# A language-model tower on one core: the rounds of the last scan chunk, the tail and the front put in another order

## Chip, cores and metric

One core of one Trainium2 chip. The metric is the device time of one execution in microseconds (us).

## What is computed

For 2 sequences of 1024 tokens: an embedding (a table, and spectra of the token frames, interpolated), a layer norm, a bidirectional Mamba block whose result is added, then a linear layer (a weight with a LoRA product added to it), causal attention with rotary positions, and an MLP whose values are rounded to narrow formats. Cut to what the change touches:

```python
def _layernorm(x, axis=-1, eps=1e-05):
    m = jnp.mean(x, axis=axis, keepdims=True)
    v = jnp.var(x, axis=axis, keepdims=True)
    return (x - m) / jnp.sqrt(v + eps)
...
oe = te * cos + to * sin
oo = -te * sin + to * cos
```

Each part works on the norm of the running sum `resid` (2048 tokens x 256), and is added to it. The Mamba scan is `h = dA_t * h + dBu_t` over 512 channels with 16 states each, forward and backward.

## The kernel before, in words

Five engines run a program each (`block.sync`, `gpsimd`, `tensor`, `scalar`, `vector`), in strict order of their own list, and meet in semaphores. There is no planner: the order of work is written by hand. The 2048 tokens are 16 tiles of 128, in 4 groups of 4 tiles; two groups are a sequence.

**Front.** Groups 0 to 3 are embedded into PSUM (`embed`, two banks each), get statistics on VectorE (`tile_stats`, `mean_var`), a square root on ScalarE (`deviation`, line 1148), a reciprocal (`invert_std`, line 1562) and a norm (`make_norm`) on VectorE. The norm is transposed on TensorE (`transpose_group`) and copied to `normT` by ScalarE (`copy_group`, line 1181). Beside it, `resid` gets the embedding plus its norm: `find_coefs` (line 1573, VectorE) makes gain and shift, `add_norm` applies them, on ScalarE for groups 0, 1 and 3 and on VectorE for group 2. The first chunk's u is projected with one tap (`project_first_u`), tapped by ScalarE (`tap_first_u`), convolved on VectorE (`convolve_first_u`, three ops for each of four blocks), and goes through silu (`silu_first_u`). `project_x` makes the low part, `copy_low` (line 1214) copies and stores it, `project_dt`, `soft_exp`, `soft_log` and `finish_dt` (line 1631) make dt. ScalarE's functions need a table; `preload_act_table_set` and `exp_tables` load one.

**Scan.** 8 chunks `c` of 512 tokens, each of 32 units `i` (16 states for each of two pairs of channel blocks). A unit: GpSimd's `drive` (line 576) multiplies the input; ScalarE's `decays` (line 1243) writes two exponentials to PSUM, in banks 2 to 5, and waits for the unit two before; VectorE's `scan` (line 1637, two ops) runs the recurrence; the weighing with C is VectorE's `weigh` (line 1653) or, for 11 of 32 units (`ON_POOL`), GpSimd's `weigh_here`; TensorE's `reduce_state` (line 787) adds it up in banks 0 and 1, `take_y` (line 1661) takes it out and gates it. `drive` waits for the reduction seven units before. SyncE loads one row of B and one of C for each unit. On every engine a function `side(c, i)` is called behind unit `i` and holds the other work, in banks 6 and 7 (`SIDE_A`, `SIDE_B`). In chunks 0 to 6 this is the next chunk's projection; in chunk 7, which has no next one, it is the early tail:

**Early tail.** `PLAN` lists the rounds: lin 0, lin 1, qkv 0, qkv 1 (the first four, `EARLY`, are begun in chunk 7), lin 3, lin 2, qkv 3, attention 0, qkv 2, attention 1, MLP 0 to 3. An early round is: statistics (`early_stats`), deviation (`early_deviation`), reciprocal (`early_rstd`), norm (`make_early_norm`, ScalarE), two transposes (`transpose_early`), a copy (`copy_norm`, line 1316) to `xT`, and the product. A linear round's product (`token_major`) is added by `add_lin` (line 1698). A qkv round's q and k products (`project_qk`, line 833) are copied to `qk_raw` by `copy_qk` (line 1323), v by `copy_v`. Before, all but k and v of qkv 1 is made in chunk 7.

**Tail.** Behind the last unit, TensorE's list stands at lines 1040 to 1063, ScalarE's at 1464 to 1478, VectorE's at 1808 to 1823: the output product of chunk 7 (`transpose_gated`, `copy_gated`, `out_project`, `add_out`), k and v of qkv 1, the rotary turns of q and k of groups 0 and 1 (`turn_raw`, line 1799, four VectorE ops each for q and k) whose sums GpSimd makes (`add_rope`), and rounds 4 to 7 with the norm made on VectorE (`tail_normalise`, line 1764) and the linear bias added by GpSimd (`add_bias`, line 604). A loop over `REST` follows: qkv 3, whose turns VectorE takes straight from PSUM (line 1836), then attention 0, and so on. The first attention scores (line 1012) wait for these turns:

```python
pe.wait_ge(xt_copied, 2 * r)
pe.wait_ge(rope_mul, 8 * (g_ + 3))
pe.wait_ge(v_copied, 2 * (g_ + 3))
pe.wait_ge(rope_add, 8 * (g_ + 1))
attend_scores(QT * g_)
```

## Time and profile before

| | |
|---|---|
| median of 3 runs | 1175.97 us (1175.51 to 1175.99) |
| the profiled execution, its own time | 1176.03 us |
| its span in the trace | 1174.2 us |
| busy share of the span | TensorE 84%, VectorE 84%, GpSimd 77%, ScalarE 56% |
| chunk 7 of the scan | 849.93 to 963.09 us |
| tail up to the first scores | 963.09 to 1005.45 us |

Times are from the span's start. In the rows PE is TensorE's matmul, DVE VectorE, ACT ScalarE, POOL GpSimd. A row of a timeline is: start, duration, engine, line and operation, out<-in, xcount, and in brackets the idle time ahead of it with what ended it. A row of several instructions (x4) has the time from the first's start to the last's end; neighbouring rows may overlap by about 0.1, as one instruction starts in the tail of another. A row of windows is: the stretch, its length, busy time (and count) of PE, weight load, DVE, ACT and POOL, PEclk (the granted TensorE clock, 1.00 is 2.4 GHz), DMA share, GB/s. The chain of waits goes back from the end, at each step to what released it.

### The profile page before, as it was taken

Reading aid. Unit: us, or ns where it says so; the run is one execution under the profiler, and the core shown is the slowest. Engines: PE = TensorE matmul, PEld = TensorE weight load, DVE = VectorE, ACT = ScalarE, POOL = GpSimd, SP = SyncE. Lnnn points to the kernel's source line nnn. Section 1 sums busy time; section 2 is a strip of 40 time slices with the busy share of each in tenths; the row PEclk is TensorE's granted clock in tenths of the full one; section 3 lists DMA queues with packets and bytes.
Section 4 is the critical chain, followed back from the end, with each engine's and each line's share of the span. In section 5 each row is a group of like instructions: output and inputs, shape, how many; then the busy total and the mean of one; then the engine's idle time right before and its main releaser. Section 6 shows DMA issues by size and latency. Waiting matters only on the chain.

```text
span 1174.2 us, 13230 instructions
## 1 busy us (share of the span) xinstructions
PE 988.9 (84%) x4436; PEld 664.7 (57%) x4436; DVE 981.1 (84%) x1099; ACT 658.7 (56%) x1098; POOL 899.7 (77%) x419
## 2 busy tenths in 40 slices
PE   7879968986997699779977997799676588989998
PEld 5355546554755565556556655655464466666554
DVE  5888999899989998998999899989999998634131
ACT  3875764566467545765665466558664752323332
POOL 4589899889969997998899989988999767210000
PEclk8879878987997699779968987898789799999999
DMA  9234444444435444354454443443574411000011
GB/s 267 91 112 169 134 161 156 145 145 151 163 117 173 155 158 143 128 162 143 146 160 156 162 151 134 157 158 131 164 249 154 135 63 37 1 0 1 1 37 36
DMA packets 86032, 149.83 MB, mean 128 GB/s; under 512 B 12017, under 2 KB 17991, under 8 KB 85673
## 3 DMA queue, kind: packets, MB, share of 16 engines
q1 hardware_dynamic: 85132, 148.38, 38.6%
q8 instruction: 35, 0.57, 0.2%
q10 hardware_dynamic: 832, 0.60, 0.2%
q14 instruction: 33, 0.27, 0.1%
HBM read 146.33 MB, written 2.62 MB: 127 GB/s over the span
## 4 chain that ended last, share of the span: by engine, by line
PE 51%; DVE 21%; ACT 10%; issue 9%; POOL 5%; DMA 3%; SPq 0%; POOLq 0%; DVEq 0%; ACTq 0%
PE psum L726 16%; PE psum L795 11%; DVE psum L1651 10%; PE psum L1107 5%; DVE state L1658 4%; PE psum L771 4%; DVE state L1651 3%; PE psum L1036 3%; ACT psum L1260 3%; DMA b_bc<-bc_scratch 3%; POOL state L582 3%; PE psum L1012 3%; POOL state L601 2%; PE psum L734 2%; PE psum L828 1%
## 5 line engine op out<-in xcount | busy, mean ns | idle before, releaser
L582 POOL TENSOR_TENSOR state<-dtu,b_bc 128x1024 f32<-128x1024 f32 x255 | 594.3, 2358 | 14.0 <-PE psum L795 14.0
L795 PE MATMUL psum<-ident,state 128*128 128x128 f32 x2048 | 317.2, 314 | 149.9 <-DVE state L1658 131.6
L1260 ACT ACTIVATE psum<-dt,a_neg 128x512 f32<-128x512 f32 x512 | 332.2, 682 | 156.7 <-DVE state L1658 116.9
L795 PEld LDWEIGHTS psum<-ident,state 128*128 128x128 f32 x2048 | 279.0, 163 | 244.9 <-DVE state L1658 123.8
L601 POOL TENSOR_TENSOR state<-state,c_bc 128x1024 f32<-128x1024 f32 x88 | 207.4, 2357 | 50.8 <-issue 19.8
L1651 DVE TENSOR_TENSOR_SCAN psum<-psum,carry,state 128x512 f32<-128x512 f32 x168 | 205.9, 1272 | 9.3 <-ACT psum L1260 9.3
L1651 DVE TENSOR_TENSOR_SCAN psum<-psum,state 128x512 f32<-128x512 f32 x168 | 195.8, 1211 | 19.3 <-ACT psum L1260 16.6
L1658 DVE TENSOR_TENSOR state<-psum,c_bc 128x1024 f32<-128x1024 f32 x168 | 205.6, 1224 | 5.2
L726 PE MATMUL psum<-normT,fold_w 128*128 128x512 f32 x448 | 201.4, 592 | 0.0
L726 PEld LDWEIGHTS psum<-normT,fold_w 128*128 128x128 f32 x448 | 80.6, 190 | 81.1 <-issue 81.1
L1651 DVE TENSOR_TENSOR_SCAN state<-psum,carry,state 128x512 f32<-128x512 f32 x88 | 107.7, 1266 | 3.4 <-ACT psum L1260 3.4
L1651 DVE TENSOR_TENSOR_SCAN state<-psum,state 128x512 f32<-128x512 f32 x88 | 102.5, 1206 | 0.9 <-POOL state L582 0.9
L734 PE MATMUL psum<-z_w,normT 128*128 128x512 f32 x128 | 70.8, 685 | 0.0
L1256 ACT COPY carry<-psum 128x2 f32<-128x2 f32 x84 | 13.1, 156 | 89.9 <-DVE state L1658 89.7
L771 PE MATMUL psum<-out_w,dtu 128*128 128x256 f32 x256 | 58.6, 382 | 4.7 <-ACT dtu L1241 4.7
L1107 PE MATMUL psum<-xT,w 128*128 128x512 f32 x128 | 55.7, 593 | 0.8 <-ACT xT L1321 0.8
L771 PEld LDWEIGHTS psum<-out_w,dtu 128*128 128x128 f32 x256 | 47.4, 190 | 12.4 <-ACT dtu L1241 6.6
L1859 DVE TENSOR_TENSOR mlp_q<-psum,b_q 128x512 f16<-128x512 f32 x8 | 5.5, 692 | 52.8 <-PE psum L828 52.8
L755 PE MATMUL psum<-low,row_w 49*128 49x512 f32 x64 | 45.8, 852 | 1.8 <-DVE dt L1634 1.1
L1212 ACT ACT_TABLE_LOAD x34 | 43.6, 1283 | 0.6
L1107 PEld LDWEIGHTS psum<-xT,w 128*128 128x128 f32 x128 | 24.0, 190 | 29.8 <-issue 28.2
L617 POOL TENSOR_TENSOR qT<-rope 128x512 f32<-128x512 f32 x4 | 5.1, 1269 | 46.1 <-DVE rope L1836 46.1
(150 smaller groups left out, 1111.0 us busy)
## 6 DMA issues: line engine op xcount, KB each, us to landing
b_bc<-bc_scratch SPq DMA_DIRECT2D x256, 256.0 KB, 3.6
c_bc<-bc_scratch SPq DMA_DIRECT2D x256, 256.0 KB, 3.6
w<-in_w SPq DMA_DIRECT2D x2, 1024.0 KB, 7.0
out<-resid SPq DMA_DIRECT2D x8, 256.0 KB, 2.2
conv_bc<-in_f_conv_w SPq DMA_DIRECT2D x1, 1024.0 KB, 9.1
conv_bc<-in_b_conv_w SPq DMA_DIRECT2D x1, 1024.0 KB, 9.2
proj_w<-in_proj_w SPq DMA_DIRECT2D x1, 654.5 KB, 5.4
ids<-in_ids SPq DMA_DIRECT2D x2, 256.0 KB, 5.8
```

The lines of the kernel that those rows point to most:

```text
L582: pool.tensor_tensor(state[:, n % RING, :, :], dtu_s[slot_of(c)][:, 2 * pair:2 * pair + 2, :], b_bc[:, r, :].unsqueeze(1).to_broadcast([P, ...
L601: pool.tensor_tensor(h, h, c_bc[:, r, :].unsqueeze(1).to_broadcast([P, 2, CHUNK]), ALU.mult).then_inc(pool_weighed, 1)
L726: mm = pe.matmul(dst, fold_w[:, d, k, tap, m * P:(m + 1) * P], normT[:, k, off:off + CHUNK], start=(tap == 0 and k == 0), stop=(tap == TAP ...
L734: mm = pe.matmul(dst, normT[:, k, off:off + P], z_w[:, d, k, :], start=(k == 0), stop=(k == KD - 1))
L755: mm = pe.matmul(dst, row_w[0:LOW + 1, d, m * P:(m + 1) * P], low[0:LOW + 1, :], start=True, stop=True)
L771: mm = pe.matmul(dst[:, t * DM:(t + 1) * DM], dtu_s[slot_of(c)][:, m, tb * P:(tb + 1) * P], out_w[:, d, m, :], start=(m == 0), stop=(m == ...
L795: mm = pe.matmul(y_block(t, m2), state[:, n % RING, m2, t * P:(t + 1) * P], ident[:, :], is_transpose=True, start=(opens and t % 2 == 0 an ...
L1107: mm = pe.matmul(bank[2 + n % 4], w1[:, k, m * P:(m + 1) * P], x_[:, k, :], start=(k == 0), stop=(k == KD - 1))
L1212: act.preload_act_table_set("natural_log_exp_and_others")
L1260: act.activation(banks[:, m2, :], dt_s[slot_of(c)][:, m, :], ACT.Exp, scale=a_neg[:, d, q, m:m + 1]).then_inc(decay_ready, 1)
L1651: dve.tensor_tensor_scan(to, a, h, start, ALU.mult, ALU.add).then_inc(scanned, 1)
L1658: dve.tensor_tensor(state[:, n % RING, :, :], slot_banks(n), c_bc[:, r, :].unsqueeze(1).to_broadcast([P, 2, CHUNK]), ALU.mult).then_inc(we ...
```

## The change

Front: the coefficients of groups 0, 1 and 3 move from VectorE to ScalarE; the reciprocal root of groups 2 and 3 is made on ScalarE with Ln and Exp in place of Sqrt and VectorE's reciprocal; the addition of group 1 moves to VectorE, behind the convolutions; ScalarE's taps and silus are gathered, and one table load fewer stands there (in unit 3 of chunk 0 two fewer); TensorE embeds group 2 ahead of the low product. Chunk 7: lin 0's product directly behind its transposes, group 1's transposes behind that, later rounds two units sooner, k of qkv 1 at unit 29. Tail: k is gone, the two v halves and the deviation of round 5 stand elsewhere, the turns of group 1 one step later, and the norm of round 7 ahead of the last turn.

```diff
+        minus_mean = sb("minus_mean", [P, GROUPS, GRP])
...
+        mean_flipped = sem("mean_flipped")
...
+            pe.wait_ge(banks01_used, 1)
+            embed(2, range(GRP))
...
-            project_x(0, (0,))
+            project_x(0)
...
-            pe.wait_ge(banks01_used, 1)
-            embed(2, range(GRP))
-            project_x(0, (1,))
-            project_x(0, (2,))
-            project_x(0, (3,))
...
-                    if i == 9:
+                    if i in (9, 10):
...
-                        transpose_early(1, 0, SIDE_A)
-                        transpose_early(1, 1, SIDE_B)
+                        token_major((SIDE_A, SIDE_B), xT[:, 0], lin_w, KD, lin_done, (i - 9,))
                     if i in (11, 12):
+                        pe.wait_ge(lin_added, i - 10)
+                        transpose_early(1, i - 11, (SIDE_A, SIDE_B)[i - 11])
+                    if i in (14, 15):
...
-                        token_major((SIDE_A, SIDE_B), xT[:, 0], lin_w, KD, lin_done, (i - 11,))
-                    if i in (14, 15):
-                        pe.wait_ge(lin_added, i - 13)
...
-                    if i == 19:
+                    if i == 17:
...
-                    if i == 20:
+                    if i == 18:
...
-                    if i == 23:
+                    if i == 21:
...
-                    if i == 25:
+                    if i == 23:
...
-                    if i == 27:
+                    if i == 25:
...
-                    if i == 29:
+                    if i == 27:
...
+                    if i == 29:
+                        pe.wait_ge(qk_copied, 6)
+                        project_qk(xT[:, 1], wk, (SIDE_A, SIDE_B))
...
-            pe.wait_ge(qk_copied, 6)
+            pe.wait_ge(qk_copied, 8)
...
-            project_qk(xT[:, 1], wk, bank[2:4])
+            token_major(bank[4:6], xT[:, 1], wv, KD, v_done, (0,))
...
-            token_major(bank[4:6], xT[:, 1], wv, KD, v_done, (0,))
...
-            token_major(bank[4:6], xT[:, 1], wv, KD, v_done, (1,))
-            pe.wait_ge(qk_copied, 8)
...
+            token_major(bank[4:6], xT[:, 1], wv, KD, v_done, (1,))
...
+            def rstd_by_log(i):
+                act.wait_ge(norm_step, NORM_STEPS * (i + 1))
+                act.activation(std[:, i, 1, :], meanvar[:, i, :, 1], ACT.Ln, scale=1.0 + EPS, bias=eps[:, 1:2])
+                act.activation(std[:, i, 0, :], meanvar[:, i, :, 1], ACT.Ln, bias=eps[:, 0:1]).then_inc(std_ready, 1)
+                act.wait_ge(std_ready, i + 1)
+                act.activation(rstd[:, i, :, :], std[:, i, :, :], ACT.Exp, scale=-0.5).then_inc(rstd_ready, 1)
+            def flip_mean(i, count):
+                act.mul(minus_mean[:, i, :], meanvar[:, i, :, 0], -1.0).then_inc(mean_flipped, 1)
+                act.wait_ge(mean_flipped, count)
+            def find_coefs(i):
+                act.wait_ge(rstd_ready, i + 1)
+                act.activation(gain[:, i, :], rstd[:, i, 0, :], ACT.Identity, bias=1.0)
+                for p in range(GRP):
+                    ins = act.activation(shift[:, i, p:p + 1], minus_mean[:, i, p:p + 1], ACT.Copy,
+                                         scale=rstd[:, i, 0, p:p + 1])
+                ins.then_inc(coef_ready, 1)
             def add_norm(i, tiles, banks_used=None):
...
+            flip_mean(0, 1)
+            find_coefs(0)
...
-            add_norm(0, range(GRP), banks01_used)
+            flip_mean(1, 2)
...
+            find_coefs(1)
...
+            add_norm(0, range(GRP), banks01_used)
+            tap_first_u(2, FIRST_U[2])
...
-            silu_first_u(0)
-            tap_first_u(2, FIRST_U[2])
-            add_norm(1, range(GRP), banks23_used)
-            silu_first_u(1)
...
-            silu_first_u(2)
-            copy_group(1, 2)
-            silu_first_u(3)
-            act.preload_act_table_set("sqrt_and_others")
-            act.wait_ge(low_cleared, 1)
-            copy_low(0)
-            deviation(2)
+            for m in range(MI):
+                silu_first_u(m)
...
+            act.wait_ge(low_cleared, 1)
+            copy_low(0)
+            copy_group(1, 2)
+            rstd_by_log(2)
...
                     if i == 3:
-                        deviation(3)
-                        exp_tables()
+                        rstd_by_log(3)
+                        flip_mean(3, 3)
+                        find_coefs(3)
                     if i == 8:
...
-                    if i == 12:
+                    if i == 15:
...
-                    if i == 18:
+                    if i == 16:
...
+                    if i == 18:
+                        make_early_norm(2)
                     if i == 20:
-                        make_early_norm(2)
+                        copy_norm(2, (SIDE_A, SIDE_B))
                     if i == 21:
...
                     if i == 22:
-                        copy_norm(2, (SIDE_A, SIDE_B))
+                        copy_qk(0, 0, (SIDE_A, SIDE_B))
+                    if i == 23:
+                        make_early_norm(3)
                     if i == 24:
-                        copy_qk(0, 0, (SIDE_A, SIDE_B))
-                        make_early_norm(3)
+                        copy_qk(0, 1, (SIDE_A, SIDE_B))
                     if i == 26:
-                        copy_qk(0, 1, (SIDE_A, SIDE_B))
+                        copy_v(0, (SIDE_A, SIDE_B))
                     if i == 28:
-                        copy_v(0, (SIDE_A, SIDE_B))
+                        copy_norm(3, (SIDE_A, SIDE_B))
                     if i == 30:
-                        copy_norm(3, (SIDE_A, SIDE_B))
+                        copy_qk(1, 0, (SIDE_A, SIDE_B))
...
-            copy_qk(1, 0, (SIDE_A, SIDE_B))
+            copy_qk(1, 1, (SIDE_A, SIDE_B))
...
-            copy_qk(1, 1, bank[2:4])
...
+            tail_deviation(EARLY + 1)
...
-            tail_deviation(EARLY + 1)
...
-            def add_norm(i):
+            def add_norm(i, banks_used):
...
-                ins.then_inc(banks01_used, 1)
+                ins.then_inc(banks_used, 1)
...
-            find_coefs(0)
...
-            find_coefs(1)
...
+            add_norm(1, banks23_used)
...
-            invert_std(2)
...
-            add_norm(2)
+            add_norm(2, banks01_used)
             def finish_dt(c, pair):
...
-                    if i == 3:
-                        invert_std(3)
-                        find_coefs(3)
...
+                    if i == 11:
+                        add_lin(0, SIDE_A, 0)
+                    if i == 12:
+                        add_lin(0, SIDE_B, 1)
                     if i == 13:
-                        add_lin(0, SIDE_A, 0)
-                    if i == 14:
-                        add_lin(0, SIDE_B, 1)
+                        early_stats(2)
                     if i == 15:
-                        early_stats(2)
+                        early_rstd(2)
                     if i == 16:
...
-                        early_rstd(2)
                     if i == 18:
...
-                    if i == 21:
+                    if i == 20:
...
-            turn_raw(1, 0)
...
+            turn_raw(1, 0)
...
+            tail_normalise(EARLY + 3)
...
-                    if r < len(ROUNDS):
+                    if EARLY + 3 < r < len(ROUNDS):
...
```

## Rows read from the trace of the kernel before

**Rows 1.** view by windows: last chunk, then tail; columns as told above
```profile
849.93:963.09 113.16, 78.95 (x440) 63.27 (x440) 110.80 (x114) 68.04 (x124) 101.70 (x50) 0.86 0.48 157
963.09:1005.45 42.36, 37.19 (x169) 27.73 (x169) 35.03 (x83) 11.80 (x22) 26.96 (x20) 1.00 0.10 31
```

**Rows 2.** chain of waits in the tail: start us, us, what
```profile
965.06 3.44 PE psum L836 x8
968.49 0.87 PE psum L762 x8
969.37 1.73 PE psum L828 x8
...
975.42 3.47 PE psum L771 x16
```

**Rows 3.** timeline of ACT in the tail: start us, us, engine line op out<-in xcount
```profile
967.07 0.30 ACT L1439 ACTIVATE std<-meanvar,eps 128x4 f32<-128x4 f32 x1
...
969.01 1.08 ACT L1241 COPY dtu<-psum 128x512 f32<-128x512 f32 x2
```

**Rows 4.** timeline of DVE in the tail (first turn, add, norms, last psum turn)
```profile
968.91 0.69 DVE L1805 TENSOR_TENSOR rope<-qk_raw,cos 128x512 f32<-128x512 f32 x1
...
978.92 0.69 DVE L1672 TENSOR_TENSOR resid<-resid,psum 128x512 f32<-128x512 f32 x1 [3.64 <-PE psum L771]
...
981.91 1.38 DVE L1781 TENSOR_SCALAR norm_e<-resid,meanvar,rstd 128x256 f32<-128x256 f32 x4
...
989.19 2.44 DVE L1781 TENSOR_SCALAR norm_e<-resid,meanvar,rstd 128x256 f32<-128x256 f32 x4
...
997.40 3.16 DVE L1781 TENSOR_SCALAR norm_e<-resid,meanvar,rstd 128x256 f32<-128x256 f32 x4
...
1004.67 0.67 DVE L1836 TENSOR_TENSOR rope<-psum,sin 128x512 f32<-128x512 f32 x1
```

**Rows 5.** timeline of POOL in the tail
```profile
969.08 7.38 POOL L611 TENSOR_TENSOR resid<-resid,lin_b 128x256 f32<-128x256 f32 x4 [10.36 <-DVE norm_e L1781]
...
980.09 1.28 POOL L619 TENSOR_TENSOR kT<-rope 128x512 f32<-128x512 f32 x1
983.37 4.96 POOL L611 TENSOR_TENSOR resid<-resid,lin_b 128x256 f32<-128x256 f32 x4 [2.00 <-DVE norm_e L1781]
...
989.52 1.31 POOL L619 TENSOR_TENSOR qT<-rope 128x512 f32<-128x512 f32 x1
```

**Rows 6.** last chunk: timeline of DVE, then PE, and one window of 3 us
```profile
940.08 2.47 DVE L1651 TENSOR_TENSOR_SCAN psum<-psum,carry,state 128x512 f32<-128x512 f32 x2 [0.94 <-ACT psum L1260]
...
930.42 5.47 PE L836 MATMUL psum<-xT,wq 128*128 128x512 f32 x8 [1.32 <-ACT xT L1321]
...
929.00:932.00 3.00, 1.68 (x3) 0.84 (x3) 2.97 (x5) 2.51 (x5) 3.00 (x2) 0.50 0.48 175
```

**Rows 7.** timeline of the front
```profile
27.46 2.53 DVE L1577 SCALAR_TENSOR_TENSOR gain<-rstd 128x4 f32<-128x4 f32 x1
...
41.70 0.58 ACT L1218 COPY low<-psum 48x512 f32<-48x512 f32 x1 [0.70 <-PE psum L742]
...
43.21 1.28 ACT L1212 ACT_TABLE_LOAD   x1
...
45.62 1.90 DVE L1585 TENSOR_SCALAR resid<-psum,gain,shift 128x256 f32<-128x256 f32 x4
...
48.43 1.23 DVE L1634 SCALAR_TENSOR_TENSOR dt<-psum,dt 128x1024 f32<-128x1024 f32 x1 [0.92 <-ACT dt L1237]
```

**Rows 8.** timeline of DVE in chunk 0, unit 3 and unit 5
```profile
67.15 2.38 DVE L1579 SCALAR_TENSOR_TENSOR shift<-meanvar,rstd 128x4 f32<-128x4 f32 x1
...
75.82 2.34 DVE L1651 TENSOR_TENSOR_SCAN psum<-psum,state 128x512 f32<-128x512 f32 x2 [2.78 <-ACT psum L1260]
```

**Rows 9.** view by windows: the shortest and the longest chunk between
```profile
182.70:295.00 112.30, 95.74 (x432) 64.81 (x432) 106.90 (x92) 65.21 (x93) 105.06 (x46) 0.86 0.47 153
295.00:408.10 113.10, 95.59 (x433) 64.56 (x433) 104.15 (x92) 69.83 (x122) 103.73 (x46) 0.85 0.44 147
```

## The prediction, made before the changed kernel was run

> **What bounds the kernel now.** I read the busy time by stage first [rows 1]. The last chunk of the scan takes 113.2 us, and VectorE is busy for 110.8 of it: it is VectorE's stretch, and nothing that only moves work between TensorE and ScalarE can shorten it by more than the gaps. The tail up to the first attention scores takes 42.4 us with TensorE at 37.2 and VectorE at 35.0: here neither is the bound throughout, so the chain counts. The attention and MLP stretches behind it are not touched. Then I read each engine in order of time in the tail [rows 2 to 5], in the last chunk [rows 6] and in the front [rows 7, 8]. The reader should look at which engine's row ends just where the next engine's begins.
>
> The profiled execution took 1176.03 us (span 1174.2), the median of the runs is 1175.97; so a sum made in the trace carries over to the median within 0.1.
>
> **Tail, first part.** After the last state reduction TensorE works without a gap from 963.09 to 978.9 [rows 2]: transposes of the gated output, the k product of the second group (3.44 us from 965.06), a v product of 1.73 us, the first output product, the transposes of the next norm, the second output product, which ends at 978.9. VectorE has stood idle for 3.64 us when that lets it add the output at 978.92 [rows 4]. The change takes the k product out: 3.44 us less ahead of that point. Not all is gained. The output product needs the last two ScalarE copies (1.08 us, [rows 3]), and ScalarE now reaches them after the deviation, which ends at 967.37 and whose own table load and statistics don't move. The transposes they copy end at 965.05 + 1.73 + 0.87 = 967.65 (the second pair's first half is there sooner), so the copies end near 968.5 and the output product starts there, 0.85 us later than 971.05 - 3.44 = 967.6. Gain: 3.44 - 0.85 = **2.6 us**; the addition starts at 976.3. ScalarE's two copies of that k (from 967.28 on) also leave. The second v half goes behind the product that follows; its reader is the attention, so it costs nothing, and if TensorE were late it would be 1.73 us on the transposes of round 5 (TensorE is through with it at 981.5, VectorE has the norm no sooner than 980.7, so it stays just hidden).
>
> **Tail, second part.** From 979.64 to 1005.36 VectorE does the same list before and after: 25.7 us, mostly back to back [rows 4]. The list is only reordered, so its work is unchanged; what changes is where it meets GpSimd. Four tiles of a norm take 1.38 us at 981.91 but 2.44 at 989.19 and 3.16 at 997.40: each of the slow ones begins while GpSimd is inside an instruction (the rope sum at 989.52 and the one before it; the casts near 998) and goes on when it ends [rows 5]. After the change:
> - The round-5 norm starts at 976.3 + (981.91 - 978.92) = 979.3. GpSimd is then in the rope sums of group 0, which don't move, since they hang on the turns that start at 968.91; they end at 981.4. As at 989.19, the norm ends 0.8 us behind the last sum, at 982.2, instead of 980.7: a **loss of 1.5**.
> - Then the two linear additions (1.2) directly; their products, moved ahead of the v half, end at 976.3 + 3.45 = 979.8. The round-6 norm starts at 985.7. GpSimd's bias additions of group 2 run from 982.2 and, with no turn beside them, take 4 x 0.7 = 2.8, to 985.0 (4.96 before, as the turns overlapped them). So this norm is free: **gain 1.06**.
> - The turn, two additions (TensorE's product for them runs from 984.4 to 987.9, ahead of their place at 989.4), then the round-7 norm at 992.8. GpSimd has done q's two sums by 991.9 and waits for the second turn; the casts stand behind that. Free: **gain 1.78**.
> - The second turn and the eight psum turns end at 1001.3. TensorE: transposes at 987.9, copies, q and k products from 990 to 996.9, v to 1000.4, copied at 1001.0, just ahead of it. The scores start near 1001.4.
> Sum of the tail: 2.6 - 1.5 + 1.06 + 1.78 = **3.9 us**. Bounds: 2.6 if the slow norms only change places and one of them is worse (below it, 1.3, if both old ones remain and the new one comes on top); 5.4 if none is blocked.
>
> At this place a rule can be weighed. The row shows more than one instruction's blocking: GpSimd's first bias addition starts at 969.08, just behind the first turn, and the four take 7.38 us against 2.8 free; it got through only when all eight turns were done, 4.8 us [rows 4, 5]. The Trainium skill, SBUF — State Buffer, section "Who interferes with whom", says that one of the two takes the shared pair for a whole instruction and the other is blocked until then. By that rule GpSimd would slip in between the turns, the rope sums would end before 979.3, and the tail would give 1.5 us more. I go by the row.
>
> **Last chunk.** No VectorE work is added, the same 4 additions, 8 statistics and reciprocals stand at other units. Unit by unit each finds its input: the first linear product runs at 885.4 to 887.2 where transposes ran, and its addition comes behind the scan of unit 11 at 890.3; group 1's transposes then wait for that addition, with only TensorE's reductions behind them, which VectorE's weighing keeps waiting anyway. The round-2 reciprocal waits for a deviation that ScalarE ends about 0.5 us sooner. What VectorE did lose was 0.94 us at 940.08 [rows 6]: ScalarE had waited for the q product (930.42, 5.47 us at a partly halved clock), then made a norm of four tiles, and was late with the decay. In the new order the norm is made at unit 23 and a copy of the k product stands ahead of the decay of unit 25 instead. TensorE starts that k product at unit 21, behind two reductions and the skip products: from 930.7, 1.8 + 1.8 us at full clock, then 3.44: end 937.7, copied by 938.3, decay ready at 939.0, just in time for the scan at 939.15: no wait. At half clock for the reductions, as the granted 0.50 at 929 to 932 in [rows 6] suggests, it ends near 939.6 and the scan waits 1.8. I take the middle, 0.9: **nothing gained or lost**; bounds +0.94 and -0.9. The added k product at unit 29 sits where q's was (956.8 to 960.2), q's two units earlier in an idle stretch of TensorE; cover: the weighing of units 29 and 30. If it fails, the last reduction is late by up to 3.4.
>
> **Front.** The scan (first at 52.79) starts behind dt, finished from 48.43 on, after 0.92 us of idle VectorE [rows 7]. Before it ScalarE runs the chain: last silu, a table load, copy of the low part at 41.70, two square roots, a second load (1.28 us at 43.21), exp of a, three dt passes. Now there is one load; but a 1.43 us copy of group 1 and a third small op come in between. VectorE's coefficient of group 1, which hung for 2.53 us at 27.46, goes to ScalarE; the convolutions start 1.6 sooner, but the third and fourth taps are behind the 1.9 us addition of group 0 and end them near 38.3 (was 39.0). Then: silu 38.9, load 40.2, exp 40.6, low copy 41.2, group copy 42.6, logs and exp 43.8, dt passes to 47.5: 0.9 sooner. VectorE, though, takes over group 1's addition (1.9, hidden in its idle 2.5 us ahead of 43.22), gets the reciprocal root at 43.8 instead of 43.4 and has the norm and the addition behind it (4.1 us to the end of [rows 7]'s 45.62 op): free at 47.9. So dt finishes **0.5 us** sooner, bounds +1.0 and -0.5 (a TensorE at half clock for the low product). No DMA is moved in any of the parts; SyncE's queue loads the rows of B and C as they are asked for.
>
> In unit 3 of chunk 0 VectorE loses a coefficient op of 2.38 us and ScalarE two table loads. Both are covered: VectorE stands idle 2.78 us at 75.82 for ScalarE's decay, which waits for z products of TensorE, which wait for the weighing of unit 2 [rows 8]. **Nothing**, and the idle time becomes longer.
>
> **Sum:** 3.9 + 0 + 0.5 = 4.4 us: 1176.0 - 4.4 = **1171.6**.
>
> **Rivals.**
> 1. The wait at unit 25 grows. For: the copy of a late product stands right ahead of a decay, at a time of low clock. Against: three us more of lead than before. If both q and k run at half clock the scan waits about 3: 4.4 - 2 = 2.4 gained, 1173.6. Chance 0.15.
> 2. The k product isn't early enough, so that the change doesn't do what it says: its wait for ScalarE's copy of q, which stands behind the decay of unit 30, holds TensorE in front of the last reductions. The copy's slot is 953.4 and q ends at 954.2, so 2.6 us of room speak against. Then the 2.6 of the tail's first part goes: 1.8 gained, 1174.2. Chance 0.1.
> 3. No norm is blocked at all: GpSimd gets in between two turns at 969 to 974, its sums end before 979.3, and the loss of 1.5 falls away: 1170.1. Against: it stayed out through all eight in [rows 5]. Chance 0.12. (This is what the Trainium skill's page named above would have.)
> 4. Slower: TensorE's clock. In the scan loop, stretches from unit 7 to 16 are products back to back (3.44 us each at full clock). The shift by 0.5 us moves the idle times before which the clock fell. If one such group in two of the eight chunks ran at half clock, each costs 3.44: 6.9 lost, 2.5 net, 1178.5. It decides from the second such group on. Against: the five chunks from 182.7 to 745.8 take between 112.3 and 113.1 us each [rows 9]. Chance 0.05.
> The forecast keeps 0.58.
>
> **Numbers.** 0.2% is 2.35 us, about what a measurement of this kernel can tell from no change: the edge is 1173.6. The forecast and rival 3 lie beyond it, rival 1 on it (half of it each way), rival 2 within. Faster 0.77, same 0.18, slower 0.05. Range 1169.0 (all the good bounds, 5.4, 0.94 and 1.0, would be 1168.7) to 1174.3 (rival 2, with a little of its own doubt).
>
> **What would show it.** Second output addition about 2.6 us closer to the last weighing; norms of rounds 6 and 7 at 1.38 us and round 5 above 2; scores 38.5 us after the chunk's end instead of 42.4; no VectorE wait over 1 us in the last chunk; first scan at 52.3. It is wrong if the scores move by under 2.5 us, or if chunks 1 to 6 change length.

## The result, and the profile after

The changed kernel takes **1171.19 us** (median of 8 runs, 1169.98 to 1172.99) against 1175.98 for the kernel before in the same comparison (8 runs, from 1175.23): ratio 0.994, 95% interval 0.9911 to 0.9969. The two medians alone divide to 0.9959, which is 4.8 us; the ratio, estimated over all the runs (one of before took 1187.34), says 7.1 us, and its interval 3.6 to 10.5. The forecast was 1171.6, 4.4 us less than before, range 1169.0 to 1174.3. That this lies so close to the median is partly luck: the last chunk lost 0.8 us where nothing was forecast, and the median moved by some 1.6 us more than tail, last chunk and the forecast start of the scan account for. The profiled execution took 1170.29 us, near the low end of its runs. Three runs of the kernel before in later comparisons, at 2396 to 5265 us, were disturbed and are left out everywhere.

I set four landmarks side by side. They are the starts of the first scan, of the last chunk's first and second gated output (both on VectorE), and of the first attention scores (on TensorE). They part the time into front, loop (seven chunks and the first half of the last), last half chunk and tail; in the profiled run of before these take 52.79, 860.12, 51.31 and 41.23 us, after 52.53, 857.29, 52.10 and 37.76. (In the prediction the tail began at the last state reduction, 1.1 us earlier; the difference is the same.) So of the 5.7 us between these two executions 2.8 lie in the loop, for which nothing was forecast.

The tail, timeline of DVE in the kernel after (start us, us, engine line op, in brackets the idle time before it), which answers to [rows 4]:

```profile
974.17 0.69 DVE L1693 TENSOR_TENSOR resid<-resid,psum 128x512 f32<-128x512 f32 x1 [2.06 <-PE psum L773]
...
977.15 2.74 DVE L1800 TENSOR_SCALAR norm_e<-resid,meanvar,rstd 128x256 f32<-128x256 f32 x4
...
983.39 1.39 DVE L1800 TENSOR_SCALAR norm_e<-resid,meanvar,rstd 128x256 f32<-128x256 f32 x4
...
990.68 1.39 DVE L1800 TENSOR_SCALAR norm_e<-resid,meanvar,rstd 128x256 f32<-128x256 f32 x4
...
997.10 0.69 DVE L1856 TENSOR_TENSOR rope<-psum,cos 128x512 f32<-128x512 f32 x1 [0.23 <-POOL kT L621]
```

The second output addition now starts 12.25 us behind the last gated output (961.92) instead of 14.70. The norms of rounds 5, 6 and 7 take 2.74, 1.39 and 1.39 us, where they took 1.38, 2.44 and 3.16: the slow one is now the first. A wait of 0.23 us is new. The timeline of POOL says what the first norm meets ([rows 5] before):

```profile
976.56 1.27 POOL L619 TENSOR_TENSOR kT<-rope 128x512 f32<-128x512 f32 x1
977.78 1.32 POOL L621 TENSOR_TENSOR kT<-rope 128x512 f32<-128x512 f32 x1
979.98 2.77 POOL L613 TENSOR_TENSOR resid<-resid,lin_b 128x256 f32<-128x256 f32 x4 [0.88 <-DVE norm_e L1800]
```

The norm starts inside the third rotary sum and the fourth comes on top; the second bias addition, 4.96 us before, is free at 2.77.

The last chunk, unit 25, timelines of PE, ACT and DVE after ([rows 6] before):

```profile
927.70 3.50 PE L797 MATMUL psum<-ident,state 128*128 128x128 f32 x16 [2.60 <-DVE state L1679]
...
932.82 3.60 PE L838 MATMUL psum<-xT,wk 128*128 128x512 f32 x8
```
```profile
934.74 0.59 ACT L1347 COPY qk_raw<-psum 128x512 f32<-128x512 f32 x1 [1.68 <-PE psum L838]
936.46 0.59 ACT L1347 COPY qk_raw<-psum 128x512 f32<-128x512 f32 x1 [1.13 <-PE psum L838]
936.94 2.52 ACT L1280 ACTIVATE psum<-dt,a_neg 128x512 f32<-128x512 f32 x4
```
```profile
937.77 2.47 DVE L1672 TENSOR_TENSOR_SCAN psum<-psum,carry,state 128x512 f32<-128x512 f32 x2 [1.77 <-ACT psum L1280]
```

Read them backwards: the scan waits 1.77 us for a decay, the decay stands behind two copies of k, the copies wait 1.68 and 1.13 us for the k product, and that one is late because the reductions ahead of it took 3.50 us, mostly at half clock (granted 0.54 over 927.7 to 931.2 us; in this trace 16 of them take 1.97 at full clock).

The front, DVE and PE after ([rows 7, 8] before), and last the z products of before:

```profile
47.66 1.22 DVE L1655 SCALAR_TENSOR_TENSOR dt<-psum,dt 128x1024 f32<-128x1024 f32 x1
...
50.87 1.40 DVE L1576 BATCH_NORM_STATS2 stats<-resid 128x6 f32<-128x256 f32 x4 [0.67 <-ACT resid L1188]
...
52.53 2.34 DVE L1672 TENSOR_TENSOR_SCAN state<-psum,state 128x512 f32<-128x512 f32 x2
...
74.24 2.35 DVE L1672 TENSOR_TENSOR_SCAN psum<-psum,state 128x512 f32<-128x512 f32 x2 [4.01 <-ACT psum L1280]
```
```profile
64.55 3.29 PE L797 MATMUL psum<-ident,state 128*128 128x128 f32 x16 [1.53 <-DVE state L1679]
67.68 3.60 PE L736 MATMUL psum<-z_w,normT 128*128 128x512 f32 x8
```
```profile
68.05 4.80 PE L734 MATMUL psum<-z_w,normT 128*128 128x512 f32 x8
```

dt is finished 0.77 us sooner, but the next statistics then wait 0.67 us for ScalarE's copy of embedded tiles, which TensorE made at half clock (granted 0.50 over 48 to 52 us, 0.75 before), so the first scan is only 0.26 sooner. In unit 3 the scan's wait grew from 2.78 to 4.01, as forecast for a covered coefficient. New is what the last two fences show: the z products took 3.60 us and not the 4.80 of before; they are the same products of the same size (granted clock 0.50 over 66 to 68 us and 0.69 over 68 to 72 before, 0.67 and 1.00 after).

### The profile page after: what moved, and what is told of

Same layout as the page of the kernel before. It is cut to its first block, busy times and chain, and to the rows that moved or that the text cites. A ratio compares the mean times of both kernels' runs of the same rounds, so it can differ in the third digit from the quotient of the medians.

```text
span 1168.5 us, 13241 instructions
## 1 busy us (share of the span) xinstructions
PE 985.6 (84%) x4436; PEld 664.0 (57%) x4436; DVE 975.4 (83%) x1095; ACT 656.7 (56%) x1111; POOL 897.1 (77%) x419
## 4 chain that ended last, share of the span: by engine, by line
PE 52%; DVE 25%; issue 10%; ACT 9%; POOL 2%; DMA 1%; DVEq 0%; POOLq 0%; SPq 0%; ACTq 0%
PE psum L728 16%; DVE psum L1672 13%; PE psum L797 11%; PE psum L1106 5%; DVE state L1679 5%; PE psum L773 4%; DVE state L1672 4%; PE psum L1037 3%; PE psum L1013 3%; ACT psum L1280 2%; PE psum L736 2%; PE psum L757 2%; PE psum L830 2%; POOL state L603 1%; PE psum L786 1%
## 5 line engine op out<-in xcount | busy, mean ns | idle before, releaser
L797 PE MATMUL psum<-ident,state 128*128 128x128 f32 x2048 | 314.0, 312 | 150.9 <-DVE state L1679 133.2
L797 PEld LDWEIGHTS psum<-ident,state 128*128 128x128 f32 x2048 | 276.2, 162 | 244.1 <-DVE state L1679 132.1
```

The lines of the kernel that those rows point to most:

```text
L797: mm = pe.matmul(y_block(t, m2), state[:, n % RING, m2, t * P:(t + 1) * P], ident[:, :], is_transpose=True, start=(opens and t % 2 == 0 an ...
```

## The experiments

Executions of one kernel with the new front lay 2 to 5 us apart, those with the old front up to 14. The four later comparisons ran on four different chips, and the median of the kernel before was 1177.9, 1178.3, 1183.9 and 1176.3 us in them; so medians are held against before of the same comparison, pieces are compared in traces, and medians only where they differ by more. The table holds every profiled run; "z" is the duration of the first eight z products, all times in us.

```
kernel         time     front   z     loop    last   tail
before         1176.03  52.79   4.80  860.12  51.31  41.23
before_2       1175.54  53.21   4.36  859.18  51.32  41.24
after          1170.29  52.53   3.60  857.29  52.10  37.76
after_2        1173.01  52.07   4.85  860.52  52.10  37.73
after_3        1171.60  51.74   4.32  859.42  52.09  37.74
front_only     1175.58  52.90   4.42  859.57  51.32  41.22
front_only_2   1173.67  52.56   3.65  858.01  51.31  41.22
no_front       1172.74  52.77   4.52  859.52  52.13  37.75
k_back         1172.02  51.76   3.60  857.83  52.03  39.82
norm7_back     1173.66  52.09   3.60  857.77  52.10  40.26
copy_later     1173.72  53.29   4.83  860.45  50.51  37.77
sums_late      1174.21  53.58   3.71  858.21  52.09  39.77
unit3_back     1173.30  52.26   4.91  860.62  52.10  37.72
unit3_only     1179.52  58.48   3.60  857.90  51.31  41.23
warm_before    1173.07  52.77   3.60  857.19  51.31  41.22
warm_after     1172.17  51.84   3.60  859.90  52.09  37.76
pe_order_back  1183.82  64.27   4.13  859.11  52.08  37.72
```

**Front alone, and everything but the front.** One kernel is before with the front's hunks (unit 3 of chunk 0 among them), the other after with the front of before.

> Only the front's part of the change (group 3's coefficients in unit 3 too), the last chunk and the tail as before. Theory A (the front's own chain counts, TensorE's clock does the rest): the first scan is 0.3 to 0.7 us sooner; the gated outputs of chunks 1 to 6 are shifted by 1.6 to 4.5 us as in the changed kernel, since the granted clock falls and rises at other points; total 2 to 3 us faster. Rival B (the 3 us that the changed kernel has by chunk 3 come from run to run, not from the front): no steady shift, total within 1 us of before. Rival C (as I predicted): the shift stays at 0.5 in every chunk.

> The last chunk's and the tail's part of the change on the front of before. All theories: the last chunk loses 0.8 us in the wait at unit 25 and the tail gains 3.5, so 2.7 us faster than before; chunks 0 to 6 as before within 0.2 us. If the chunks' shift of the changed kernel shows here too, it isn't the front's.

Front alone: 1173.77 (12 runs, 1172.33 to 1175.58), ratio 0.9953 (0.9936 to 0.997). Without the front: 1174.1 (12 runs, 1172.21 to 1183.82), ratio 0.9972 (0.9944 to 1.0001). Last chunk and tail belong to their hunks alone: 52.13 and 37.75 with them, 51.32 and 41.22 without. Theory A's 2 to 3 us for the front were too few: by the medians it gained 4.1, by the ratio 5.5, so the change's surplus over the forecast is the front's, and rival B's total, within 1 us of before, is out. But the one trace taken here, the longest of its runs, shows neither a sooner scan (52.90) nor a short loop: 859.57, and 859.52 without the front, between the two traces of before. Without the front the median fell by 3.8 and the ratio says 3.3, where 2.7 was expected, within its interval.

**The k product put back into the tail.**

```diff
-                    if i == 29:
-                        pe.wait_ge(qk_copied, 6)
-                        project_qk(xT[:, 1], wk, (SIDE_A, SIDE_B))
...
             transpose_gated(last, 1, SIDE_B)
+            project_qk(xT[:, 1], wk, bank[2:4])
...
```

> The changed kernel with the k product of the second group put back behind the first transposes of the tail. Theory (3.44 us out of TensorE's list, less what ScalarE's copies keep): the second output addition comes 2.5 us later after the last gating than in the changed kernel (14.7 against 12.25), the round-5 norm is then free of the rope sums (1.4 back), the scores 1.1 to 2.5 us later. Rival (k is hidden anyway): the second addition moves by less than 0.5.

1173.84 (9 runs, 1172.02 to 1174.08), ratio 0.9958 (0.9942 to 0.9974). DVE in its tail:

```profile
977.31 0.69 DVE L1692 TENSOR_TENSOR resid<-resid,psum 128x512 f32<-128x512 f32 x1 [3.64 <-PE psum L773]
...
980.29 1.38 DVE L1799 TENSOR_SCALAR norm_e<-resid,meanvar,rstd 128x256 f32<-128x256 f32 x4
```

The output addition starts 15.69 us behind the last gated output, 3.44 later than after, the whole length of the product (2.5 was expected). The kernel before had 14.70, because its first v product stood behind the second transposes; here it stands ahead of them, as in after, and the output product waits 0.73 us for ScalarE's copies. But with the k product back the norm no longer meets the sums and takes 1.38 instead of 2.74. 3.44 - 1.36 = 2.08; the tail is 2.06 longer. Taking work off one engine here let the next one run into GpSimd, and that took 40% back.

**The round-7 norm put back behind the last turn.**

```diff
-            tail_normalise(EARLY + 3)
             turn_raw(1, 1)
+            tail_normalise(EARLY + 3)
```

> The changed kernel with the norm of round 7 behind the second turn of group 1 again. Theory (a norm on VectorE stands still while GpSimd is inside an instruction): the norm takes 2.4 to 3.2 us where it took 1.39, scores 1.0 to 1.8 us later. Rival (the order alone gave the gain, as the psum turns wait for TensorE's k product): norm at 1.39 us, scores the same.

1175.38 (10 runs, 1173.39 to 1176.21), ratio 0.9971 (0.9954 to 0.9988). DVE in its tail:

```profile
989.05 1.75 DVE L1824 TENSOR_TENSOR rope<-qk_raw,sin 128x512 f32<-128x512 f32 x1
...
994.17 3.16 DVE L1800 TENSOR_SCALAR norm_e<-resid,meanvar,rstd 128x256 f32<-128x256 f32 x4
```

The norm is at 3.16 again (+1.77), and the turn, now earlier, meets q's second rotary sum and loses 1.06 and 0.1: 2.9, less the 0.23 of the wait that is gone 2.7; 2.50 measured, against 1.0 to 1.8 expected. The order is worth more than the norm alone.

**GpSimd's rotary sums of group 0 behind its next bias addition.**

```diff
-            add_rope(0)
             add_bias(EARLY + 1, 2)
+            add_rope(0)
```

> The kernel after with GpSimd's four rotary sums of group 0 behind the bias addition of the fifth round, not ahead of it. Theory (a norm of VectorE takes 2.7 to 3.2 us instead of 1.38 when it meets rotary sums of GpSimd): the norm of the fifth round goes from 2.74 to about 1.4 us, and the sums then run into the norm of the sixth round, which goes from 1.39 to about 2.7; the tail's length changes by under 0.4 us. Rival (the fifth round's norm is slow for what it stands behind on its own engine or for its data's place): it stays at 2.7 and the sixth stays at 1.4.

1173.86 (10 runs, 1172.09 to 1176.32), ratio 0.9971 (0.9949 to 0.9994). DVE, then POOL:

```profile
979.12 1.38 DVE L1800 TENSOR_SCALAR norm_e<-resid,meanvar,rstd 128x256 f32<-128x256 f32 x4
...
983.99 4.56 DVE L1800 TENSOR_SCALAR norm_e<-resid,meanvar,rstd 128x256 f32<-128x256 f32 x4
```
```profile
983.31 1.28 POOL L619 TENSOR_TENSOR qT<-rope 128x512 f32<-128x512 f32 x1
984.53 1.33 POOL L621 TENSOR_TENSOR qT<-rope 128x512 f32<-128x512 f32 x1
985.82 1.30 POOL L619 TENSOR_TENSOR kT<-rope 128x512 f32<-128x512 f32 x1
987.09 1.31 POOL L621 TENSOR_TENSOR kT<-rope 128x512 f32<-128x512 f32 x1
```

The slow norm moves with the sums, from round 5 to round 6: the mechanism is shown. I had its price too low. The norm began inside the first sum and met all four: 4.56 us, and the tail grew by 2.01, not by under 0.4. The line's own view of the four tiles has the reason:

```profile
L1800 DVE TENSOR_SCALAR norm_e<-resid,meanvar,rstd x4: 748/1346/1349, 984.0 to 987.2; 128x256 f32<-128x256 f32 x4
```

(least, median and most ns of one): a tile that takes 0.35 us alone takes 1.35, the length of one sum. So norm tiles and sums go by turns, one of each.

**ScalarE's k copy one unit later.**

```diff
-                    if i == 24:
+                    if i == 25:
                         copy_qk(0, 1, (SIDE_A, SIDE_B))
```

> The kernel after with ScalarE's second copy of group 0's k moved back from unit 24 to unit 25 of the last chunk, behind that unit's decays. Theory (the last chunk lost 0.8 us because ScalarE stands in its list waiting for TensorE's k product at half clock, in front of the decays of unit 25): the wait of 1.77 us of VectorE at unit 25 falls below 0.5 us, the last gated output comes 1.0 to 1.8 us earlier after chunk 6's than the 52.1 us of after, and the time falls by as much. Rival (the wait moves to another unit, since ScalarE only gets the same copy later and the v product behind it is late as well): another unit waits over 1 us and the last chunk stays within 0.5 us.

1170.87 (7 runs, 1169.25 to 1173.72), ratio 0.9938 (0.9913 to 0.9963). DVE behind the decay of unit 27:

```profile
946.09 2.47 DVE L1672 TENSOR_TENSOR_SCAN psum<-psum,carry,state 128x512 f32<-128x512 f32 x2 [0.21 <-ACT psum L1280]
```

The wait of 1.77 us is gone (this one of 0.21 is all that is left) and the last half chunk takes 50.51 us, 1.6 less than after and 0.8 less than before. Its k product was at the same clock and as late, so this was the place of the copy, not the product. The median is 0.3 below that of after in the first comparison, less than runs scatter; the profiled run was the longest of the seven, for its loop (860.45). It has the lowest median of all, but only its trace tells it from after.

**TensorE kept busy ahead of chunk 0.**

```diff
             lora_third()
+            for r in range(16):
+                pe.transpose(bank[1][:, 0:P], ident[:, :], ident[:, :])
```

> The kernel before, with 16 transposes of a 128x128 block more on TensorE behind the third product of the low-rank path, where TensorE stands idle before chunk 0; their result is read by nobody. Theory A (the scan's early chunks depend on when the granted clock of TensorE comes back to full): the reduce products and the z products of chunk 0 run at full clock (z product 3.60 us each instead of 4.80), the first gated output comes 1 to 2.5 us earlier than 122.59, and the median falls by 1 to 3 us. Theory B (what front work does to VectorE alone sets the start of the scan, the clock adds nothing): the first scan stays within 0.2 us of 52.79, the gated outputs shift by less than 0.3 us, and the time stays.

> The kernel after with the same 16 transposes. Theory A: its clock was already back at 67.3 us in the profiled run, so there is less to win: first gated output 0 to 1 us earlier than 121.01, median 0 to 1.5 us below 1171.2, and the spread of its runs (1170.0 to 1173.0 us) gets smaller. Theory B: no change in either.

On before: 1176.56 (12 runs, 1173.07 to 1185.39), ratio 1.0 (0.9975 to 1.0025). On after: 1172.13 (10 runs, 1169.56 to 1173.19), ratio 0.9934 (0.9911 to 0.9958). Both traces have the z products at 3.60, and that of before has the shortest loop of all, 857.19, although VectorE's coefficient op in unit 3 took its 2.38 us as ever. For the median of before the runs don't decide: it is 1.8 us under that of before in the same comparison, inside the 1 to 3 that theory A named, but the ratio is 1.0 and its interval, 2.9 us to either side, holds both theories. On after the median did not fall (1171.19 in the first comparison) and the spread of the runs, 3.6 us, did not shrink. In warm_after the clock fell again later (0.86 over 80 to 84 us, 0.71 over 84 to 88), and the loop took 859.90. In that trace idle time filled in one place didn't hold the clock up in the next.

**Which part of the front?** Unit 3 put back in after; unit 3 alone in before; TensorE's old order in after.

```diff
-                        rstd_by_log(3)
-                        flip_mean(3, 3)
-                        find_coefs(3)
+                        deviation(3)
+                        exp_tables()
...
```
```diff
-            pe.wait_ge(banks01_used, 1)
-            embed(2, range(GRP))
...
-            project_x(0)
+            project_x(0, (0,))
             pe.wait_ge(banks23_used, 1)
             transpose_group(1, bank[2:4])
+            pe.wait_ge(banks01_used, 1)
+            embed(2, range(GRP))
...
```

> The kernel after with group 3's coefficients in unit 3 of chunk 0 made as before: two square roots on ScalarE with their table loads, then reciprocal, gain and shift on VectorE. Theory A (my prediction: beside TensorE's z products the table loads cost nothing): median within 0.5 us of after (1171.2), first gated output at the same distance from the first scan. Rival (unit 3 is where the front's surplus gain lies): median 1.5 to 2.5 us above after, near no_front.

> The kernel before with only group 3's coefficients in unit 3 of chunk 0 moved to ScalarE (log and exp in place of square root and reciprocal, no table loads, no gain and shift on VectorE); its front, last chunk and tail are those of before. Theory A (my prediction, borne out by the waits in the traces: the next scan is released by TensorE's z products): where the z products are at half clock, the first gated output stays within 0.5 us of where it stands behind the first scan before (69.8 us); the fastest runs stay within 0.6 us of 1175.2. Rival (VectorE free 2.7 to 4.2 us earlier in unit 3 lets TensorE reduce earlier and stand idle less, so that its clock comes back ahead of the z products more often): fastest runs near 1173, median 1 to 2.5 us below that of before's undisturbed runs.

> The kernel after with TensorE's front in the old order: the first x block, then transposes of group 1, embed of group 2, then the other three x blocks; everything else as in after. Theory A (the surplus gain of the front comes from when TensorE works ahead of chunk 0, and so from when its granted clock falls and returns): the clock falls at about 50 and not at 44 to 47 us, returns at about 70 and not 67 us, runs spread up to 1178 us or more as those of the old front do, median 1.5 to 3 us above after (1172.7 to 1174.2). Theory B (the front's gain is the shorter path through ScalarE and VectorE, whatever TensorE's order): embed of group 2 is later by under 1 us, first scan within 0.5 us, median within 0.8 us of after.

Unit 3 alone: 1175.77 (12 runs, 1173.15 to 1183.9), ratio 1.0001 (0.9978 to 1.0023): nothing, within some 2.7 us. Unit 3 put back: 1174.23 (8 runs, 1172.75 to 1178.18), ratio 0.9928 (0.9899 to 0.9957) of a kernel before that ran at 1183.91; its loop (860.62) is that of after_2 (860.52). In traces unit 3 is free; why that median stands 3 us above that of after, taken in another comparison, is not settled. More telling is what ran beside it on the same chip: 11 of 19 runs of before took 1183.7 to 1188.2 us, and none of these 8 with the new front more than 1178.2.

The old order in after: 1183.16 (12 runs, 1181.88 to 1184.93), ratio 1.0011 (0.9989 to 1.0033), 9 us above theory A's bound and further above B's: it is no clean test. ACT, then PE in its front:

```profile
40.26 0.31 ACT L1306 ACTIVATE a_neg<-a_neg 128x128 f32<-128x128 f32 x1
51.41 0.58 ACT L1241 COPY low<-psum 48x512 f32<-48x512 f32 x1 [10.83 <-PE psum L744]
```
```profile
36.47 1.91 PE L744 MATMUL psum<-u,xp_w 128*48 128x512 f32 x2 [2.63 <-ACT u L1222]
40.15 1.97 PE L709 MATMUL psum<-ident,norm 128*128 128x128 f32 x8 [1.78 <-DVE resid L1611]
...
46.36 4.63 PE L744 MATMUL psum<-u,xp_w 128*48 128x512 f32 x6
```

With the silus now last in ScalarE's list, TensorE holds the first x block until 36.47, and group 1's transposes, for VectorE's later addition, until 40.15; the embedding of group 2 and the other x blocks come behind both, at half clock (granted 0.53 over 36 to 44 us, 0.50 over 44 to 50). The low copy ends 10.8 us later than in after. Some 4.4 of them are the two waits of TensorE; some 5.8 are the clock, as transposes, embedding and x products take 1.97, 4.3 and 6.54 us for the 1.10, 2.3 and 3.60 of after. So the two orders belong together.

The trace of unit3_only caught the old front in a long run, 1179.52. PE, then the window from 35 to 42 us (granted clock behind the five engines' times):

```profile
35.85 1.50 PE L709 MATMUL psum<-ident,norm 128*128 128x128 f32 x8 [1.37 <-ACT resid L1183]
37.28 0.96 PE L670 MATMUL psum<-table,hot 64*128 64x179 f32 x2
...
41.60 5.26 PE L744 MATMUL psum<-u,xp_w 128*48 128x512 f32 x6
47.58 1.98 PE L757 MATMUL psum<-low,row_w 49*128 49x512 f32 x4 [0.72 <-ACT low L1241]
```
```profile
35.00:42.00 7.00, 6.15 (x25) 5.51 (x26) 5.25 (x9) 5.87 (x9) 2.11 (x2) 0.60 0.00 0
```

The same in the first trace of before:

```profile
38.84 2.77 PE L742 MATMUL psum<-u,xp_w 128*48 128x512 f32 x6
42.33 1.98 PE L755 MATMUL psum<-low,row_w 49*128 49x512 f32 x4 [0.72 <-ACT low L1218]
```
```profile
35.00:42.00 7.00, 6.06 (x30) 3.70 (x30) 5.55 (x14) 5.86 (x10) 1.76 (x2) 1.00 0.00 0
```

There the clock is 1.00, the six x products take 2.77 us and dt's product starts at 42.33. In unit3_only TensorE stands idle 1.49 and 1.37 us ahead of group 1's transposes, and the clock falls while these run (granted 0.70 over 35.8 to 37.3 us, 0.50 over 37.3 to 41); embedding and x products behind them run at half clock, and the scan starts 5.7 us later. The new order embeds group 2 ahead of the x product and then has all x blocks in one piece (36.57 to 40.2 after). No long run of the kernel before itself was traced, so that its long runs are late starts of this kind is likely, not shown.

**Once more the same kernels, for their traces.**

> The kernel before once more, for one more execution with a trace. If identical code shifts from run to run through TensorE's clock in chunk 0 to 2, then first scan and last chunk agree within 0.3 us with the first trace of before, and the gated outputs of chunks 0 to 3 differ by 1 to 8 us, which stays to the end and makes the whole difference of the two times. If shifts belong to a kernel and not to a run, all landmarks agree within 0.5 us.

> The kernel after once more, for one more execution with a trace. The same two readings: the length of the tail and of the last chunk within 0.2 us of the first trace's, and a difference of the two times that arises in chunks 0 to 2, with another length of the z products at 67 us; or all landmarks within 0.5 us.

> The kernel after a third time, for one more trace: its time lies where its z products say, 3.60 us for the first set with a time near 1170.3 or 4.4 us and more with a time near 1173; tail and last chunk within 0.2 us of the first trace's.

> The kernel with the front's part of the change alone, for a second trace. By the same reading: z products of 3.60 us with a time near 1172.4 to 1172.7, or of 4.4 us and more with a time near 1175.3; last chunk and tail within 0.2 us of those of before.

1175.54, 1173.01, 1171.60 and 1173.67 us. Last half chunk and tail repeat within 0.03 us. The loop doesn't: three traces of after have 857.29, 859.42 and 860.52. With z at 3.71 or less it took 857.2 to 858.2 in seven of eight traces (the other is warm_after); with z at 4.13 or more 859.1 to 860.6 in all nine. The exact times that I had tied to z were missed, after_3 by 1.4 us (1171.60 with z at 4.32, near 1173 expected) and front_only_2 by 1.0, since the start of the scan varies as well.

## Why the prediction came out as it did

- **Tail, first part: 2.6 us forecast, 2.45 measured.** The output product waited 0.72 us for ScalarE's copies (0.85 forecast).
- **Tail, second part.** Round 5 blocked: -1.5 forecast, -1.36 measured. Rounds 6 and 7 free: +1.06 and +1.78, as measured (1.05 and 1.77). Missed was the last group's k turn, which needs GpSimd's sums of the group before: 0.23 of wait. Another 0.2 went where neighbouring VectorE instructions no longer overlap, at that wait and behind the last linear additions. 3.9 forecast, **3.5** measured in every trace that has the whole hunk. The rival that no norm is blocked did not come: GpSimd's first bias addition stayed outside all eight turns again (966.78, the four in 7.37 us). That it would get in between two turns was my own inference. What the Trainium skill, SBUF — State Buffer, section "Who interferes with whom", states is that whoever issues first has the shared pair for the whole instruction and the other blocks; the trace of sums_late agrees, 1.35 us for a tile of 0.35.
- **Last chunk: 0 forecast, -0.8 measured.** The step that failed here is "I take the middle". The chain was right, and so was the end worked out for half clock: the reductions ran at it (granted 0.54), and the scan waited 1.77 us against 1.8. The middle of two cases is a value that neither gives, and [rows 6] had shown 0.50 at that very time. With the 0.94 of before gone, 0.8 is the loss. The k product of unit 29 cost nothing.
- **Front: 0.5 forecast for the start of the scan.** dt is 0.77 sooner in the profiled run; what I left out is the embedding that feeds the next statistics (0.67 of wait). Over traces the scan starts at 52.5 us on average in the ten kernels and repeats with the whole new front order (51.74 to 53.58, counting neither pe_order_back nor warm_after), at 52.9 in before, before_2 and no_front. So 0.4, near the term, though the ten starts scatter over 1.8 us. This holds for ordinary runs alone: the late start of unit3_only (58.48) is left out of it.
- **Unit 3: nothing, and nothing measured** in unit3_only.
- **What the sum lacked: the step that failed most is the term of nothing for TensorE's clock.** 3.5 - 0.8 + 0.4 = 3.1; the medians differ by 4.8 and the ratio says 7.1, so 1.7 to 4.0 us came from what the sum put at nothing. I looked for the clock only as rival 4, which makes the kernel slower, and my reason for a steady loop, [rows 9], was a single trace. It is the larger uncertainty both ways, and the sign that I had named for being wrong, chunks of the loop changing length, came: from gated output to gated output chunk 1 took 110.2 us after and 112.9 before. First, the loop takes 857 to 861 us on the same code, and the new front seems to meet the short one more often. Its traces suggest that a front_only run under 1174 us had the short loop (1173.67 with 858.01, 1175.58 with 859.57), and 8 of its 12 were under 1174. Of the kernel before none of the 32 runs beside them was, nor of 49 in three other comparisons; in the last comparison 4 of 22 were. Second, the old front has late starts that the new one hardly has: of 103 runs of before in all comparisons 48 took over 1178 us, and no_front, with the shorter tail, went up to 1183.82; the front alone had none above 1175.58 in 13. That the surplus is the front's is shown by front_only; how it divides between the two, and what in the front's order brings the short loop, stays open.

## What to carry to other kernels

Where a step's two bounds are "clock up" and "clock down", don't take the middle: read the granted clock of that stretch before, and forecast that case. When an engine gets earlier in a tail, list what the engine that shares its memory path does at the new time, instruction by instruction; here 3.4 us taken off TensorE became 2.1. Part the time at landmarks in several traces before a median is explained: pieces that repeat within 0.03 us can be told apart in one run each, while the loop beside them moved by 3. And count a clock that comes and goes as a term both ways, not only as a rival that loses time.

## What the runs showed of the hardware that was not expected

- VectorE's norm tiles and GpSimd's sums alternate, one instruction each (1.35 us a tile, 0.35 alone), but VectorE's turns, with two inputs, back to back, kept a GpSimd addition out for as long as they ran: one addition of 0.72 us took 5.32.

```profile
L613 POOL TENSOR_TENSOR resid<-resid,lin_b x8: 716/724/5317, 966.8 to 982.0; 128x256 f32<-128x256 f32 x8
```

- The same loop took 857.3 to 860.5 us in three executions of after (857.2 to 860.6 in all 17 traces, taken on several chips; the moved rounds in its last units change it by about 0.1), with the difference made in chunks 0 to 2. How long the z products near 67 us take at the granted clock of that moment goes with most of it. What decides which way a run goes stays open: with sixteen transposes in the idle time before it both traces had z at 3.60, but one loop took 857.19 and the other 859.90.
